# Cross-attention and feed-forward layer on one core: the layer's weights prepared ahead of attention, in eight unrolled steps

**Profiler page.** How to read it: one execution, slowest core, us unless ns; L and a number is a source line. 1 busy time by engine, 2 the same in 40 slices (tenths; PEclk the granted TensorE clock), 3 DMA queues, 4 the chain that set the end, 5 groups by cost and what they waited for, 6 DMA issues and landing times. The chain is left out here.

```text
span 4450.0 us, 56158 instructions
## 1 busy us (share of the span) xinstructions
PE 3424.6 (77%) x16934; PEld 2258.7 (51%) x16934; DVE 3261.7 (73%) x8951; ACT 2278.5 (51%) x2956; POOL 1481.9 (33%) x1287
## 2 busy tenths in 40 slices
PE   5575858888888888865775778649999999946776
PEld 3343535555555555532554555437777777722333
DVE  4398899989998999939788999723444444359996
ACT  1375758878877888832332333313333333337674
POOL 1022324433444443343454010011333333215564
PEclk8666777777777777777998899969999999977888
DMA  6200000000000000013220343343433333320111
GB/s 202 88 7 5 9 9 9 9 9 9 9 11 11 9 9 9 9 60 137 101 66 21 71 101 86 96 140 123 138 125 123 124 122 113 114 91 9 58 44 51
DMA packets 262469, 282.02 MB, mean 63 GB/s; under 512 B 60695, under 2 KB 183195, under 8 KB 261148
## 3 DMA queue, kind: packets, MB, share of 16 engines
q1 hardware_dynamic: 243146, 250.76, 18.3%
q10 hardware_dynamic: 15700, 15.42, 1.1%
q0 software_dynamic: 3328, 12.58, 0.7%
HBM read 213.68 MB, written 65.02 MB: 63 GB/s over the span
## 5 line engine op out<-in xcount | busy, mean ns | idle before, releaser
L643 PE MATMUL score<-KT,q 64*128 64x512 f32 (+1 forms) x1792 | 666.6, 519 | 287.8 <-ACT S L505 147.1
L405 DVE MAX8 cand<-S 128x8 f32<-128x100 f32 (+1 forms) x4096 | 680.6, 248 | 104.4 <-ACT S L505 66.2
L643 PEld LDWEIGHTS score<-KT,q 64*128 64x128 f32 x1792 | 429.4, 260 | 516.0 <-ACT S L505 266.0
L668 PE MATMUL up<-ctx,attnT 128*128 128x384 f32 (+1 forms) x1664 | 613.1, 517 | 0.0
L505 ACT ACTIVATE S<-score 128x1024 f32<-128x1024 f32 (+1 forms) x512 | 409.8, 832 | 124.7 <-PE score L643 124.6
L410 DVE SCALAR_TENSOR_TENSOR S<-S,tops,E 128x3202 f32<-128x3202 f32 x128 | 451.6, 3550 | 6.5 <-ACT E L532 6.5
L668 PEld LDWEIGHTS up<-ctx,attnT 128*128 128x128 f32 (+1 forms) x1664 | 324.2, 205 | 209.1 <-issue 53.8
L2090 DVE TENSOR_TENSOR ff_gelu<-ff_whole,ff_gelu 128x512 fp32r<-128x512 f32 x128 | 97.3, 760 | 429.8 <-ACT ff_gelu L2207 429.8
L514 ACT ACTIVATE E<-S,below 128x3202 bf16<-128x3202 f32 x128 | 379.6, 2965 | 28.1 <-issue 13.3
L532 ACT ACTIVATE E<-S,ebias 128x3202 f32<-128x3202 f32 x128 | 380.1, 2970 | 10.2 <-POOL ebias L362 9.9
L372 POOL TENSOR_TENSOR S<-S 128x512 f32<-128x512 f32 (+1 forms) x224 | 252.1, 1165 | 301.8 <-DVE S L410 301.5
(11 more groups left out here) (376 smaller groups left out, 6523.1 us busy)
## 6 DMA issues: line engine op xcount, KB each, us to landing
s_hankel<-scratch_K SPq DMA_DIRECT2D x128, 256.0 KB, 4.4
ff_w_low<-scratch_w1l SPq DMA_DIRECT2D x112, 256.0 KB, 2.6
ff_w_low<-scratch_w2l SPq DMA_DIRECT2D x112, 256.0 KB, 2.6
x_in<-in_x SPq DMA_DIRECT2D x8, 1024.0 KB, 6.8
scratch_xt<-xt_prep POOLq DMA_DIRECT2D x8, 1024.0 KB, 8.5
q<-scratch_qt SPq DMA_DIRECT2D x128, 64.0 KB
X<-in_L_ffn_w SPq DMA_DIRECT2D x2, 4096.0 KB, 21.2
mod_xt<-scratch_xt SPq DMA_DIRECT2D x32, 256.0 KB, 2.7
```

What stands on the lines that cost most here:

```text
L405: nc.vector.max(cand[:, h, 8 * k:8 * k + 8], S[:, b, h, k * SEG:end])
L643: last = nc.tensor.matmul(score[k % 2][:, j % 2, 0:w], lhsT=q[at, part, h // 2, :], rhs=KT[at, h // 2, chunk(j)], start=(part == 0), stop= ...
L668: last = nc.tensor.matmul(up[:, 0:DV], lhsT=attnT[0:w, e, c - 4 * g, :], rhs=ctx[0:w, c, :], start=(c == 0), stop=(c == GC - 1))
```

**Starting point.**

| what | value |
|---|---|
| time, median of 3 | 4449.06 us |
| profiled execution: time / span | 4451.71 us / 4450.0 us |
| TensorE busy, share of the span | 3424.6 us, 77% |
| VectorE busy | 3261.7 us, 73% |
| ScalarE busy | 2278.5 us, 51% |
| GpSimd busy | 1481.9 us, 33% |
| moved by DMA | 282.02 MB, mean 63 GB/s |
| mean granted TensorE clock | 0.825 of full |

**Computes.**

```python
# text x: 4096 x 512, context: 3202 x 384
xt = layernorm(x)
Q, K = xt @ Wq, ctx @ Wk                          # 4 heads of 32
attn_mean = mean over heads of softmax over the 32 largest scores
u = attn_mean @ ctx                               # V = ctx @ Wv, so c_t = u @ Wv
film_in, film_out = c_t @ W_film_in + b_film_in, c_t @ W_film_out + b_film_out
y = s4d(film_in applied to layernorm(xt))         # kernel from log_dt, A, C: exp(dt*A), its powers, dC
xt = xt + (film_out applied to y)
h = layernorm(xt) * g_ffn + b_ffn
xt = layernorm(xt + gelu(h @ W1 + b1) @ W2 + b2)
x = x + xt
x = x + bit_ffn(layernorm(x), quant(w1), quant(w2))
# quant(w): s = 1/mean(|w|); clip(round(w*s), -1, 1)/s
```

**Change tried.**

`prepare_attention` and `layer_weights` become one stage, `prepare`, ahead of attention, written out as eight steps of 512 rows of x. The context, Wv, `w1`, `w2` and the state-space parameters arrive in the turned layout, made by the host, so the matmuls and copies that turned them on the chip are gone (x is still turned there). The products with Wv (four blocks of 12 matmuls, in the even steps), those with `b_ffn` (one block of four in each odd step), the tables, and the rounding of `w1` and `w2` are dealt out over the steps. Scaling and rounding move to ScalarE, clipping to VectorE; GpSimd only issues DMA. x is normalised in place, in two buffers. `W`, `root` and the film weights go to DRAM and are loaded again by `modulate`. Vector b1 is added in the feed-forward stage. The rest of the kernel is as before.

```diff
-            prepare_attention(nc, sem, const, a, KT, dram)
+            prepare(nc, sem, const, a, KT, mean, dram)
             end_phase()
             attention(nc, sem, const, a, KT, dram)
...
-                    layer_weights(nc, sem, const, a, W, root, wf, fb, X, mean, dram)
-                    end_phase()
-                    modulate(nc, sem, const, a, wf, fb, X, dram)
+                    modulate(nc, sem, const, a, W, root, wf, fb, X, dram)
... prepare, VectorE
+                def base(q):
+                    if q + 1 < QUADS:
+                        moments(q + 1)
+                    if q:
+                        low_queries(q - 1)
+                    if q < KEYS:
+                        low_keys(q)
+                    if q + 1 < QUADS:
+                        normalise(q + 1)
+                steps()
+                moments(0)
+                normalise(0)
+                base(0)
+                film_offsets()
+                magnitudes()
+                base(1)
+                quarter_turns()
+                base(2)
+                invert_mean(0)
+                series()
+                base(3)
+                clip(0)
+                quadrants()
+                base(4)
+                doublings(range(1, 4))
+                factors()
+                base(5)
+                invert_mean(1)
+                first_root()
+                doublings(range(4, LEVELS))
+                base(6)
+                clip(1)
+                second_root()
+                base(7)
+                low_queries(QUADS - 1)
... prepare, ScalarE (steps 2 and 3)
+                base(2)
+                copy_turned(2)
+                copy_total(0)
+                copy_product(2)
+                scale(0)
+                base(3)
+                copy_turned(3)
+                copy_product(3)
+                finish(0)
... prepare, TensorE
+                for q in range(1, QUADS):
+                    if q < KEYS:
+                        keys(q)
+                    turn_x(q)
+                    if q in TOTALS:
+                        total_size(TOTALS.index(q))
+                    product(q)
+                    queries(q)
... prepare, SyncE
+                for q in range(QUADS):
+                    if q:
+                        store_queries(q - 1)
+                    if q + 2 < KEYS:
+                        load_keys(q + 2)
+                    if q + 2 < QUADS:
+                        load_x(q + 2)
+                    if q + 1 < QUADS:
+                        store_x(q + 1)
+                    if q + 2 < QUADS:
+                        load_ring(q + 2)
+                    store_product(q)
... modulate
+                sp.dma_start(wf[:], dram["wf_in"][:, :, :]).then_inc(s["wf_loaded"], 16)
+                sp.dma_start(fb[:], dram["fb"][1, :].partition_broadcast(P)).then_inc(s["rows_in"], 16)
...
+                act.dma_start(W[:], dram["W"][:, :, :, :]).then_inc(s["tables_in"], 16)
+                act.dma_start(root_table[:], dram["root"][:, :, :]).then_inc(s["tables_in"], 16)
```

More of the change, by code:

```diff
@@ L110, in prepare_attention @@
         rstd = sb("rstd_prep", [P, QUAD])
-        cx = sb("cx_prep", [P, 2, QUAD, DV])
-        cxT = sb("cxT_prep", [P, VC, QUAD * P])
+        cxT = sb("cxT_prep", [P, 2, VC, BANK])
+        wvT = sb("wvT_prep", [P, DC, DV])
+        ring = sb("ring_prep", [P, 2, DC, BANK])
+        film = sb("film_prep", [P, VC, BANK])
+        gate = sb("gate_prep", [P, 1])
+        fb = sb("fb_prep", [P, 2, 8])
+        offset = sb("offset_prep", [P, DC])
+        row = sb("row_prep", [1, 2, BANK])
+        next_w = sb("next_prep", [P, PIECES, HID])
+        rounded = sb("rounded_prep", [P, 2, HID], BF16)
+        junk = sb("junk_prep", [P, HID], BF16)
+        sizes = sb("sizes_prep", [P, 2, PIECES])
+        total = sb("total_prep", [P, 2])
+        inverse = sb("inverse_prep", [P, 2])
+        every = sb("every_prep", [P, P])
+        plus_round = sb("plus_round_prep", [P, 1])
+        minus_round = sb("minus_round_prep", [P, 1])
+        sc = sb("sc_prep", [P, 5, PAIRS])
+        wide = {n: sb(n + "_prep", [P, 2, PAIRS]) for n in ("x", "t", "r", "p", "z", "sin", "cos", "m", "o", "b1", "b2", "mag")}
+        whole = sb("whole_prep", [P, 2, PAIRS], I32)
+        t = [sb(f"t{k}_prep", [P, PAIRS]) for k in range(8)]
+        W = sb("W_prep", [P, LEVELS + 1, 2, PAIRS])
+        root = sb("root_prep", [P, 2, PAIRS])
         tp = ps("tp_prep", [P, DC, BANK])
@@ L134, in _ @@
[L134 to L140, removed]
+                w1_s = a["W1"].rearrange("(c p) (k n) -> k p c n", p=P, n=BANK)
@@ new lines, in load_ring @@
+                def load_ring(q):
+                    if q >= 2:
+                        sp.wait_ge(s["mp_done"], uses_to(q - 2))
+                    if q in FILMS:
+                        side, half = divmod(q // 2, 2)
+                        src = a["W_film_" + SIDES[side]].rearrange("(c p) n -> p c n", p=P)[:, :, half * D:(half + 1) * D]
+                    else:
+                        src = w1_s[q // 2, :, :, :]
+                    sp.dma_start(ring[:, q % 2], src).then_inc(s[f"ring_in{q % 2}"], 16)
@@ new lines, in store_queries, with store_product @@
+                def store_queries(q):
+                    sp.wait_ge(s["q_low"], q + 1)
+                    sp.dma_start(dram["qt"][:, :, q * BANK:(q + 1) * BANK].rearrange("c p t -> p c t"), qt[:, q % 2].bitcast(F32)).then_inc(s[f"q_stored{q % 2}"], 16)
+                def store_product(q):
+                    sp.wait_ge(s["mp_read"], uses_to(q))
+                    if q in FILMS:
+                        side, half = divmod(q // 2, 2)
+                        sp.dma_start(dram["wf_" + SIDES[side]][:, :, half * D:(half + 1) * D], film[:]).then_inc(s["film_stored"], 16)
+                    else:
+                        k = q // 2
+                        sp.dma_start(dram["b1"][k * BANK:(k + 1) * BANK].unsqueeze(0), row[:, k % 2]).then_inc(s[f"row_stored{k % 2}"], 16)
@@ new lines, in _ @@
+                sp.dma_start(dram["fb"].rearrange("j (p e) -> p j e", e=8), fb[:]).then_inc(s["fb_stored"], 16)
+                store_queries(QUADS - 1)
+                for k in range(2):
+                    sp.wait_ge(s[f"xt_stored{k}"], 16 * (QUADS // 2))
+                    sp.wait_ge(s[f"q_stored{k}"], 16 * (QUADS // 2))
+                sp.wait_ge(s["film_stored"], 16 * len(FILMS))
+                for k in range(2):
+                    sp.wait_ge(s[f"row_stored{k}"], 16 * 2)
+                sp.wait_ge(s["fb_stored"], 16)
@@ new lines, in _ @@
+                pool.wait_ge(s["xt_ready"], 1)
+                for k in range(PIECES):
+                    load_piece(0, k)
+                for k in range(PIECES):
+                    store_piece(0, k)
+                    load_piece(1, k)
+                for k in range(PIECES):
+                    store_piece(1, k)
+                pool.wait_ge(s["tables_ready"], 1)
+                pool.dma_start(dram["W"][:, :, :, :], W[:]).then_inc(s["tables_stored"], 16)
+                pool.dma_start(dram["root"][:, :, :], root[:]).then_inc(s["tables_stored"], 16)
@@ L177, in _ @@
+                pool.wait_ge(s["tables_stored"], 32)
+                for k in range(2):
+                    pool.wait_ge(s[f"next_stored{k}"], 16 * PIECES)
             @block.vector
             def _(dve):
[L179 to L189, removed]
-                    dve.drain()
-                    dve.sem_inc(s["x_read"], 1)
@@ L205, in _, with then, moments @@
[L205 to L209, removed]
+                v = nc.vector
+                def then(*_):
+                    dve.drain()
+                def moments(q):
+                    dve.wait_ge(s[f"x_in{q % 2}"], 16 * (q // 2 + 1))
+                    for k in range(QUAD):
+                        v.bn_stats(stats[:, k, :], xt[:, q % 2, k, :])
+                    dve.drain()
+                    for k in range(QUAD):
+                        last = v.bn_aggr(mv[:, k, :], stats[:, k, :])
+                    last.then_inc(s["std_wanted"], 1)
@@ new lines, in normalise, with low_queries @@
+                def normalise(q):
+                    dve.wait_ge(s["std_ready"], q + 1)
+                    then(v.reciprocal(rstd[:], rstd[:]))
+                    for k in range(QUAD):
+                        last = v.tensor_scalar(xt[:, q % 2, k, :], xt[:, q % 2, k, :], mv[:, k, 0:1], rstd[:, k:k + 1], ALU.subtract, ALU.mult)
+                    last.then_inc(s["xt_ready"], 1)
+                    dve.drain()
+                def low_queries(q):
+                    dve.wait_ge(s["q_high"], q + 1)
+                    v.tensor_tensor(qt[:, q % 2, 1], qp[:], qt[:, q % 2, 0].bitcast(F32), ALU.subtract).then_inc(s["q_low"], 1)
@@ new lines, in invert_mean, with clip @@
+                def invert_mean(m):
+                    dve.wait_ge(s["mp_read"], total_use(m) + 1)
```

(237 more changed lines are left out.)

609 lines of the change are left out of this document (151 added, 458 removed).

**Estimate beforehand.** It took two stages between barriers, chains of waits whose lengths count in full, as what the change touches. Terms: -155 (weights' stage) + 38 (longer first stage) + 8 (modulation, feed-forward) = -109 us: 4340 us, 8 in 10 between 4318 and 4375.

**Outcome.** Run time went down by 2.8%.

The changed kernel took 4324.07 us (median of 4, 4321.64 to 4326.77), the kernel before 4448.02 us beside it: ratio 0.9721, 95% interval 0.9704 to 0.9738, 124 us less. Its profiled execution has a span of 4323.7 us against 4450.0.

What follows compares the result with a forecast made beforehand.

Steps and rivals of the forecast that it cites:

- The two stages are chains of waits, not full engines, and end on the path: Preparation of attention (to 176.9 us) and the weights' stage (some 155 us): engines mostly wait; barriers make each length count in full.
- The 155 us of the weights' stage go away: The layer's weights, from 1982.5 to about 2138 us, vanish as a separate stage: -155 us.
- The longer first stage, 24 us a step plus 20, 215 us in all: Preparation of attention takes on the weights' work: 24 us a step, 20 us start and tail, 38 us more.
- engine sums, 160 to 175 us: In the longer first stage, no engine's work alone was to explain more than 160 to 175 us.
- upper bound for TensorE, 203 + 15 us: First stage: about 234 matmuls of 512 columns, 102 to 203 us, and some 15 us of turning x.
- VectorE, put at 160 us: First stage: tables about 80 us, clips about 10, work on x and keys about 9 a step.
- 42 us a step, its way to a loss: First stage: TensorE at 0.869 us a matmul and blocked copies gain nothing, about 4465 us; slower was given 0.02.
- No engine alone sets the step, the hand-overs do: First stage: each step hands work from TensorE to ScalarE to VectorE and back, hence 24 us a step.
- ScalarE's rounding blocks the copies that TensorE waits for: First stage: part of the way to about 4465 us, where a step takes 42 us.
- Modulation pays 6 us for its film weights, the feed-forward start 2: Modulation loads film weights that lay in SBUF, about 6 us; feed-forward start about 2 us; together +8 us.
- Attention was taken as unchanged: The stage after preparation: the forecast's sum holds no term for a change in attention's own length.

**Why the prediction was right, and where its sum was off.**

The kernel before took 4448 us and the changed one 4324 us; 4340 us was forecast, with 4318 to 4375 as range, so direction and time held. The terms did not all hold.

The main cause is that independent chains now share the same steps. The weights' work in the steps on rows and keys is worth 58 us: with that work moved back into a stage of its own behind attention, and otherwise the same (VectorE 141.4 us busy in the two stages, 140.6 us in the merged one), the two last 251.6 us against 193.4 us, and the kernel takes 4378.6 us. This includes the 22.6 us that the separate stage waits for its own first loads. The blocks of keys between the row steps are worth another 56 us: with the weights' work still apart, putting the keys back behind the rows takes the stage on rows and keys from 105.7 to 161.8 us. Together that is 114 of 140 us; the two stages were 176.9 + 156.2 = 333.1 us, and the merged one is 193.4 us.

- **The two stages are chains of waits, not full engines, and end on the path.** This held for the first stage, and for the second only in part. Turning the inputs on the host, alone, changed nothing that could be measured (ratio 0.9995, 0.9985 to 1.0004): two stages lost 5 us, although their TensorE work fell from 195.3 to 161.5 us (98.2 + 97.1 to 91.0 + 70.5). In the first stage that work had lain beside a ring: in each block of 512 keys the matmuls, ScalarE's copy and VectorE's difference follow one another, and the next block's matmuls wait for the difference. In the second, VectorE was close to full: from 2000 to 2100 us it was busy for 90.1 us, a part of it slowed beside GpSimd (below). Three of the windows of the kernel before, with VectorE as the third busy time:

```profile
2020.00:2040.00 20.00, 9.24 (x22) 1.41 (x22) 18.87 (x34) 17.66 (x19) 4.41 (x2) 0.84 1.01 408
2040.00:2060.00 20.00, 20.00 (x50) 6.08 (x49) 17.00 (x37) 2.46 (x3) 4.83 (x3) 0.82 0.02 6
...
2080.00:2100.00 20.00, 4.22 (x5) 1.85 (x6) 17.93 (x17) 1.99 (x4) 13.08 (x2) 0.50 0.00 0
```

- **The 155 us of the weights' stage go away.** They do, 156.2 us. This says where the time stood, not why it is not paid again.
- **The longer first stage, 24 us a step plus 20, 215 us in all: mis-sized.** It lasts 193.4 us. From the first query matmuls to the last, seven steps take 142.9 us (38.5 to 181.4), 20.4 us each. The term was to add 38 us and adds 16.5 us. The forecast had taken 24 us a step where its engine sums, 160 to 175 us, would make 20 to 22 us. It worked the length up from the steps and did not name the 56 us that the keys alone lost in the old stage by following one another. Its sums are loose: eight times 24 plus 20 is 212, not 215; its own upper bound for TensorE, 203 + 15 us, lies above the 175 us that no engine should pass (TensorE was busy for 132.3 us, and VectorE, put at 160 us, for 140.6 us); and 42 us a step, its way to a loss, makes 4481 us by the same sum, not 4465.
- **No engine alone sets the step, the hand-overs do.** The first half held: with the state-space tables left out VectorE has 67.7 us less to do and the stage gets 14.8 us shorter; with 8.4 MB more of DMA it gets 4.5 us longer (one execution each). The second half was not isolated.
- **ScalarE's rounding blocks the copies that TensorE waits for**, named as part of the way to a loss. It does happen in the changed kernel, 13.0 us at one place, and is too small to undo the gain.
- **Modulation pays 6 us for its film weights, the feed-forward start 2.** Modulation's first film product came 6.9 us later after its start; from there to the end the difference is 0.2 us, so the 2 us are not seen.
- **Attention was taken as unchanged.** It was 6.3 us longer in the profiled execution. Over the seven kernels profiled here, none of which changes attention, it took from 1802.9 us to 1816.0 us; what moves it was not tried.

So -156.2 + 16.5 + 6.9 + 6.3 + 0.2 = -126.3 us in the profiled spans, against a forecast of -109. The missing 17 us are the first stage's length (put 22 us too long) and 2 us in the other two terms, less attention's 6.3 us, which by chance hid a part of the miss.

The remaining 25 of 140 us lie in both stages. The stage on rows and keys, with the keys behind the rows as before, is still 15 us shorter than it was (176.9 to 161.8 us); the host's layout alone gave 1 us of that, and GpSimd only issued DMA and set constants there. The weights' stage, apart, is 10 us shorter (156.2 to 145.9 us), of which the layout alone gave 4 us. A part of these 10 us may be the end of GpSimd's arithmetic beside VectorE. In the kernel before, a subtraction and an addition of 256 columns in the tables:

```profile
L1277 DVE TENSOR_TENSOR lw_t<-lw_t 128x256 f32<-128x256 f32 x2 | 6.6, 3347 | 0.1
```

and in the kernel after the same two:

```profile
L405 DVE TENSOR_TENSOR t_prep<-t_prep 128x256 f32<-128x256 f32 x2 | 0.8, 423 | 0.1
```

They took 3347 ns on average while GpSimd scaled and clipped `w1` and take 423 ns now. The Trainium skill, "SBUF — State Buffer", section "Who interferes with whom", says that a VectorE instruction with two inputs in SBUF contends with a GpSimd instruction that reads SBUF; the trace agrees, by this number. VectorE's busy time in the weights' stage fell from 116.1 us before to 78.6 us when the new work stands there by itself, yet that stage only from 156.2 to 145.9 us: VectorE waits 22.6 us for the first loads and later up to 8.4 us at once for ScalarE, and the stage ends 16.9 us after VectorE's last instruction, behind ScalarE's rounding and the stores of the rounded weights and of the tables. No run isolated GpSimd's part.

**What to carry to other kernels.**

A chain that goes round through several engines leaves each of them idle for much of the time: with the turned layout alone, TensorE was busy for 19.6, VectorE for 13.3 and ScalarE for 9.8 of 44 us in the blocks of keys. Another independent chain laid between its steps then costs less than it does alone. The keys added about 10 us to the rows instead of 66 (an estimate: the first block started at 96.0 us when the keys stood behind the rows, that stage ended at 161.8 us, and with the keys between the rows at 105.7 us). The weights' work added 87.7 us (193.4 less 105.7) instead of 145.9. Taking work out of such a chain gave nothing here, as the work did not lie on the ring itself: look at what the next round waits for before counting busy time. In a merged stage, a wait in one engine's program order (a rounding that waits for its store) also holds back what stands behind it for the other chain.

**What the runs showed of the hardware.**

Less work for TensorE went with a lower clock. With the host's layout alone, which took the turning out of the loop over blocks of keys, TensorE's busy time from 116 to 160 us fell from 25.1 to 19.6 us and its granted clock from 0.80 to 0.67, a mean between its two levels, 1.2 and 2.4 GHz. TensorE waited 5.40 us before each block there, and its six matmuls took 4.9 us, at a granted clock of 0.57 in one of them (129.7 to 134.7 us). Between row steps, with TensorE busy for 50.3 of 70 us (20 to 90 us of the kernel with the weights' work apart), the granted clock was 0.92 and the six matmuls took 2.74 us. So the clock has a share in the 56 us that the keys gave: the second to the seventh block took 27.3 us of matmuls one behind another and 14.5 us between row steps, 12.8 us less.
